# Neighbour sums of the third layer begun in the last expert steps, biases split in columns, column sums on VectorE

## The edit

Of the third layer's sums, those of tiles 0 to 6 get a PSUM bank each and are begun in the steps in which the expert pipeline empties, for the source tiles that are normalised by then; the last source tile's terms follow when it is there, and tiles 7 to 9 are summed whole between later tiles. The tiles' inner and outer products are put in another order, with two banks and two buffers for the hidden columns. The products with a column of ones go; VectorE sums the transposed tiles instead. Biases are loaded as 128 partitions of 4 columns, cut there by GpSimd and put in rows by nine small transfers, between the loads of `wA` and `wB`. The first dense product stands behind group 2, no longer 4, and waits for `wA` alone. `x3_tile` is the former loop body, unchanged.

```diff
-DENSE_AT = 4
+DENSE_AT = 2
...
+SUM_BANKS = (3, 4, 1, 5, 0, 6, 7, 5, 0, 6)
+EARLY = 7
...
-        bias_f = [xres, ups, row]
-        bias_cut = diag[:, :, :].rearrange("p h n -> p (h n)").bitcast(BF16)[:, 0:3 * D].rearrange("p (i n) -> p i n", i=3)
+        bias_c = diag[:, 0, 0:3 * FC].rearrange("p (i j) -> p i j", i=3)
+        bias_cut = diag[:, 1, 0:9 * FC // 2].bitcast(BF16).rearrange("p (r i j) -> p r i j", r=3, i=3)
 
         def cols(bank):
             return ps[:, bank, 0:FC * ROWS].rearrange("p (c n) -> p c n", n=ROWS)
 
         psAgg, psTr, psQ = cols(0), cols(1), cols(3)
+        psSum = [cols(b) for b in SUM_BANKS]
+        psU = [cols(3), cols(4)]
+        hidden_cols = (colB, diag[:, 0:FC, :])
...
             sp.dma_start(dst_i, a["dst"].rearrange("(g e) -> g e", e=EG)).then_inc(edges_in, 16)
+            for i, n in enumerate(("bl0", "bl1", "b2")):
+                sp.dma_start(bias_c[:, i, :], a[n].rearrange("(p j) -> p j", j=FC)).then_inc(bias_in, 16)
             x_tiles = a["x"].rearrange("(t p) n -> p t n", p=ROWS)
             sp.dma_start(regA[0:ROWS, 0:2, :], x_tiles[:, 0:2, :]).then_inc(x_first, 16)
-            for i, n in enumerate(("bl0", "bl1", "b2")):
-                for p in (0, 32, 64):
-                    sp.dma_start(bias_f[i][p:p + 1, :], a[n].rearrange("(o n) -> o n", o=1)).then_inc(bias_in, 16)
             sp.dma_start(wA[:, :, :], w_view(a["Wl0T"])).then_inc(sage0_in, 16)
-            sp.dma_start(wB[:, :, :], w_view(a["Wr0T"])).then_inc(sage0_in, 16)
+            sp.wait_ge(bias_cut_set, 4)
+            sp.wait_ge(bias_zero, 1)
+            for r in range(3):
+                for i in range(3):
+                    sp.dma_start(biases[32 * r:32 * r + 1, i, :], bias_cut[:, r, i, :]).then_inc(bias_set, 16)
+            sp.dma_start(wB[:, :, :], w_view(a["Wr0T"])).then_inc(sage0_own_in, 16)
             sp.dma_start(regA[0:ROWS, 2:TILES, :], x_tiles[:, 2:TILES, :]).then_inc(x_in, 16)
...
-            nc.gpsimd.memset(adj[:, ZERO_DVE + ZERO_ACT:SLOTS, :], 0.0).then_inc(adj_zero, 1)
...
-            g.wait_ge(adj_zero, 3)
-            g.wait_ge(bias_in, 16 * 9)
-            for i in range(3):
-                for p in (32, 64):
-                    last = nc.gpsimd.tensor_copy(bias_cut[p:p + 1, i, :], bias_f[i][p:p + 1, :])
-            last.then_inc(bias_cut_set, 1)
-            g.wait_ge(bias_zero, 1)
-            for i in range(3):
-                nc.gpsimd.tensor_copy(biases[0:1, i, :], bias_f[i][0:1, :]).then_inc(bias_set, 1)
+            g.wait_ge(bias_in, 16 * 3)
+            nc.gpsimd.tensor_copy(bias_cut[:, 0, :, :], bias_c).then_inc(bias_cut_set, 1)
             g.wait_ge(bias_cut_set, 1)
-            for i in range(3):
-                nc.gpsimd.tensor_tensor(biases[32:33, i, :], bias_f[i][32:33, :], bias_cut[32:33, i, :], ALU.subtract
-                                        ).then_inc(bias_set, 1)
-                last = nc.gpsimd.tensor_tensor(bias_f[i][64:65, :], bias_f[i][64:65, :], bias_cut[64:65, i, :], ALU.subtract)
-            last.then_inc(bias_cut_set, 1)
+            nc.gpsimd.tensor_tensor(bias_c, bias_c, bias_cut[:, 0, :, :], ALU.subtract).then_inc(bias_cut_set, 1)
             g.wait_ge(bias_cut_set, 2)
-            for i in range(3):
-                last = nc.gpsimd.tensor_copy(bias_cut[64:65, i, :], bias_f[i][64:65, :])
-            last.then_inc(bias_cut_set, 1)
+            nc.gpsimd.tensor_copy(bias_cut[:, 1, :, :], bias_c).then_inc(bias_cut_set, 1)
             g.wait_ge(bias_cut_set, 3)
-            for i in range(3):
-                nc.gpsimd.tensor_tensor(biases[64:65, i, :], bias_f[i][64:65, :], bias_cut[64:65, i, :], ALU.subtract
-                                        ).then_inc(bias_set, 1)
-
-            g.wait_ge(bias_set, 9)
+            nc.gpsimd.tensor_tensor(bias_cut[:, 2, :, :], bias_c, bias_cut[:, 1, :, :], ALU.subtract
+                                    ).then_inc(bias_cut_set, 1)
+            nc.gpsimd.memset(adj[:, ZERO_DVE + ZERO_ACT:SLOTS, :], 0.0).then_inc(adj_zero, 1)
...
-            def gin(t):
+            def gin_sum(t):
                 act.wait_ge(n_agg, t + 1)
-                nc.scalar.copy(colA[:, :, :], psAgg).then_inc(n_aggT, 1)
+                if t >= 1:
+                    act.wait_ge(n_u, t)
+                nc.scalar.copy(colA[:, :, :], psSum[t]).then_inc(n_aggT, 1)
+
+            def gin_relu(t):
                 act.wait_ge(n_u, t + 1)
+                if t >= 2:
+                    act.wait_ge(n_dense, t - 1)
                 for c in range(FC):
-                    last = nc.scalar.activation(colB[:, c, :], psQ[:, c, :], ACT.Relu, bias=b1c[:, c:c + 1])
+                    last = nc.scalar.activation(hidden_cols[t % 2][:, c, :], psU[t % 2][:, c, :], ACT.Relu,
+                                                bias=b1c[:, c:c + 1])
                 last.then_inc(n_uT, 1)
 
             act.wait_ge(b1_in, 64)
-            gin(0)
-            with act.Fori(1, TILES) as t:
-                gin(t)
-                x4_T(t - 1)
+            gin_sum(0)
+            for t in range(TILES):
+                if t + 1 < TILES:
+                    gin_sum(t + 1)
+                gin_relu(t)
+                if t >= 2:
+                    x4_T(t - 2)
+            x4_T(TILES - 2)
             x4_T(TILES - 1)
...
-            with v.Fori(0, TILES) as t:
+            def x3_tile(t):
...
-            v.wait_ge(x4_tr, TILES + FREE)
-            nc.vector.tensor_scalar(meanc[:, :], ps[:, 4, 0:FC], 1.0 / NODES, None, ALU.mult).then_inc(r_mean, 1)
+            def tile_sums(t):
+
+                v.wait_ge(x4_trT, t + 1 + FREE)
+                nc.vector.tensor_reduce(tile_sum[:, ds(t, 1), :].rearrange("p t c -> p (t c)"),
+                                        x4T[:, :, ds(t * ROWS, ROWS)], X, ALU.add).then_inc(x4_sum, 1)
+
+            x3_tile(0)
+            with v.Fori(1, TILES - 1) as t:
+                tile_sums(t - 1)
+                x3_tile(t)
+            x3_tile(TILES - 1)
+            tile_sums(TILES - 2)
+            tile_sums(TILES - 1)
+
+
+            v.wait_ge(x4_sum, TILES)
+            nc.vector.tensor_reduce(meanc[:, :], tile_sum[:, :, :].rearrange("p t c -> p c t"), X, ALU.add
+                                    ).then_inc(r_mean, 1)
+            v.wait_ge(r_mean, 1)
+            nc.vector.tensor_scalar(meanc[:, :], meanc[:, :], 1.0 / NODES, None, ALU.mult).then_inc(r_mean, 1)
...
-                    pe.wait_ge(sage0_in, 32)
+                    pe.wait_ge(sage0_in, 16)
...
+                    if i == 2:
+                        pe.wait_ge(sage0_own_in, 16)
...
-                        pe.wait_ge(bias_set, 9)
+                        pe.wait_ge(bias_set, 16 * 9)
...
+            def sum_term(t, f, k, i, counts, stop=False):
+                return mm(psSum[t][:, f, :], xA[0:ROWS, k, i, 128 * f:128 * f + 128],
+                          counts(k)[0:ROWS, t * ROWS:(t + 1) * ROWS], start=False, stop=stop)
+
+            def gin_part(t, ks, fs=range(FC)):
+
+                for f in fs:
+                    if 0 in ks:
+                        for i in range(2):
+                            mm(psSum[t][:, f, :], xA[0:ROWS, t, i, 128 * f:128 * f + 128], ident_h[0:ROWS, 0:ROWS],
+                               start=f == i == 0, stop=False)
+                    for k in ks:
+                        for i in range(2):
+                            sum_term(t, f, k, i, adj_h)
+
+            def gin_end(t):
+
+                for f in range(FC):
+                    sum_term(t, f, TILES - 1, 0, adj_h)
+                with pe.If(large == 1):
+                    for f in range(FC):
+                        for k in range(TILES):
+                            for i in range(2):
+                                sum_term(t, f, k, i, adj_l)
+                for f in range(FC):
+                    last = sum_term(t, f, TILES - 1, 1, adj_h, stop=f == FC - 1)
+                last.then_inc(n_agg, 1)
...
+                drained = t - TILES + 1 if isinstance(t, int) else 0
...
+                if drained == 2:
+                    gin_part(2, range(7))
+                    pe.wait_ge(ln3_done, 8 + FREE)
+                    gin_part(3, range(8))
                 if there(t - 3):
                     up(t - 3)
+                if drained == 1:
+                    pe.wait_ge(ln3_done, 7 + FREE)
+                    pe.wait_ge(f_qT, TILES + FREE)
+                    gin_part(0, range(7))
+                    pe.wait_ge(f_simS, 2 * TILES + FREE)
+                    gin_part(1, range(7))
+                elif drained == 2:
+                    pe.wait_ge(s1_aggT, TILES + FREE)
+                    gin_part(4, range(8))
+                    for n in range(3):
+                        gin_part(n, (7,))
+                elif drained == 3:
+                    gin_part(5, range(8), (2, 3))
+                    pe.wait_ge(ln3_done, 9 + FREE)
+                    for n in range(6):
+                        gin_part(n, (8,))
```

(72 more changed lines are left out.)

## What the kernel has to compute

```python
x = x + L0_gnn(layernorm(x))   # two SAGE layers: mean over neighbours @ Wl.T + bl + x @ Wr.T, relu
x = x + L0_ffn(layernorm(x))   # product-key experts: top 16 of 256 keys in each of 8 heads, gelu, softmax weights
# third graph layer
h = layernorm(x)
u = h + segment_sum(h[send], rec, num_segments=1250)
x = x + (relu(u @ W1 + b1) @ W2 + b2)
# routed attention: the column mean of layernorm(x) picks one of three parameter sets
z = layernorm(x)
logits = relu(z.mean(axis=0) @ r_w1 + r_b1) @ r_w2 + r_b2
x = x + gqa(z, *params[argmax(softmax(logits))])
```

## Where the time went without the edit

| stretch of the span, us | what runs there | TensorE busy, us | VectorE busy, us | granted clock |
|---|---|---|---|---|
| 0 to 60 | edges, first counts and dense products | 30.4 | 50.9 | 1.00 |
| 60 to 120 | counts and dense products | 60.0 | 59.8 | 1.00 |
| 120 to 200 | rest of the dense products, first sums | 80.0 | 42.2 | 0.98 |
| 460 to 500 | experts, the last full steps | 25.9 | 38.6 | 0.87 |
| 500 to 540 | experts, the last tiles | 18.4 | 16.0 | 0.76 |
| 540 to 580 | third layer | 35.6 | 4.2 | 0.99 |

### Its profile

How to read it: one execution, slowest core, us unless ns; L and a number is a source line. 1 busy time by engine, 2 the same in 40 slices (tenths; PEclk the granted TensorE clock), 3 DMA queues, 4 the chain that set the end, 5 groups by cost and what they waited for, 6 DMA issues and landing times.

```text
span 1163.7 us, 22900 instructions
## 1 busy us (share of the span) xinstructions
PE 1022.6 (88%) x7934; PEld 759.9 (65%) x7934; DVE 692.5 (60%) x1937; ACT 438.5 (38%) x1001; POOL 195.6 (17%) x339
## 2 busy tenths in 40 slices
PE   2799999989999999645999976999999999999997
PEld 1344555756666666434777756994777877777785
DVE  7999825199999999970111112330666666666663
ACT  3334421123444444452111111331545655455452
POOL 6300000034555554441000000000000000000000
PEclk9999999999999999878999987999999999999999
DMA  5500010000000000200000006410000000000000
GB/s 158 117 1 1 1 55 1 10 10 10 10 9 9 9 9 9 82 1 1 1 0 0 0 1 145 89 26 19 1 10 0 9 9 9 9 9 9 3 6 18
DMA packets 22483, 25.51 MB, mean 22 GB/s; under 512 B 9389, under 2 KB 13741, under 8 KB 22432
## 3 DMA queue, kind: packets, MB, share of 16 engines
q1 hardware_dynamic: 22432, 24.82, 8.1%
HBM read 18.42 MB, written 2.56 MB: 18 GB/s over the span
## 4 chain that ended last, share of the span: by engine, by line
PE 71%; DVE 15%; ACT 6%; issue 5%; DMA 1%; POOL 1%; DVEq 1%; SPq 0%; ACTq 0%; POOLq 0%
PE ps L1593 13%; PE ps L1586 13%; PE ps L1831 6%; PE ps L1816 6%; PE ps L1562 5%; PE ps L1606 4%; PE ps L1791 4%; PE ps L1519 3%; PE ps L1510 3%; PE ps L1792 3%; PE ps L1475 3%; DVE nmax L1408 3%; PE ps L1663 2%; ACT adj L988 2%; DVE i L1265 2%
## 5 line engine op out<-in xcount | busy, mean ns | idle before, releaser
L988 ACT ACTIVATE adj<-ps,nmax 125x226 f32<-125x226 f32 (+3 forms) x160 | 123.7, 778 | 143.7 <-DVE nmax L1408 75.9
L1408 DVE TENSOR_REDUCE nmax<-ps 125x1 f32<-125x1250 f32 x80 | 115.7, 1446 | 36.0 <-PE ps L1792 33.9
L1816 PEld LDWEIGHTS ps<-ident,adj 125*125 125x125 f32 x800 | 119.3, 189 | 17.6 <-issue 0.7
L1816 PE MATMUL ps<-ident,adj 125*125 125x125 f32 x800 | 128.8, 276 | 0.7 <-DVE regB L1424 0.3
L1586 PE MATMUL ps<-wD,colB 128*125 128x512 f32 x240 | 110.2, 602 | 18.4 <-ACT colB L941 12.2
L1346 DVE TENSOR_TENSOR xs<-xs,ps 125x512 f32 x10 | 6.9, 687 | 140.2 <-PE ps L1488 140.2
L1586 PEld LDWEIGHTS ps<-wD,colB 128*125 128x125 f32 x240 | 43.2, 187 | 70.6 <-issue 50.4
L1791 PE MATMUL ps<-adj,regA 128*125 128x512 f16 (+2 forms) x240 | 86.3, 360 | 2.8 <-ACT adj L988 2.7
L737 POOL COPY adj<-rinv 125x512 f32<-125x512 f32 x10 | 6.2, 616 | 453.8 <-DVE rinv L1446 453.8
L1792 PE MATMUL ps<-adj,regA 128*125 128x512 f16 (+2 forms) x240 | 81.7, 341 | 0.0
L1265 DVE FIND_INDEX8 i<-v,work 125x8 uint32<-125x256 f32 x160 | 63.9, 417 | 0.0
(11 more groups left out here) (256 smaller groups left out, 2177.8 us busy)
## 6 DMA issues: line engine op xcount, KB each, us to landing
xres<-in_x SPq DMA_DIRECT2D x10, 250.0 KB
adj<-adj SPq DMA_DIRECT2D x8, 312.5 KB, 5.6
out_x<-adj SPq DMA_DIRECT2D x10, 250.0 KB
regA<-in_x SPq DMA_DIRECT2D x1, 2000.0 KB
regA<-adj SPq DMA_DIRECT2D x4, 312.5 KB, 4.0
wA<-in_Wl0T SPq DMA_DIRECT2D x1, 1024.0 KB, 9.3
wB<-in_Wr0T SPq DMA_DIRECT2D x1, 1024.0 KB, 13.7
wC<-in_Wl1T SPq DMA_DIRECT2D x1, 1024.0 KB, 27.7
```

The lines of the kernel that those rows point to most:

```text
L988: nc.scalar.activation(probs[h % 2][:, lo:hi], psScore(h % 2)[:, lo:hi], ACT.Exp, bias=nmax[0:ROWS, h:h + 1], accum_out=psum_p[0:ROWS, i, ...
L1408: nc.vector.tensor_reduce(nmax[0:ROWS, h:h + 1], psScore(h % 2), X, ALU.max, negate=True).then_inc(a_max, 1)
L1816: last = tr(psTP[bank][:, ROWS * (k - lo):ROWS * (k - lo + 1)], probs[h % 2][:, ROWS * k:ROWS * (k + 1)], idr)
```

## Forecast, written ahead of the run

The prediction took TensorE to set the order in the third layer and GpSimd's bias cuts to delay the start. It summed 1166.6 - 38 (third layer) - 12 (start) = 1116 us, range 1106 to 1130.

## Timing with the edit

Run time went down by 4.6%.

| | kernel before | kernel after |
|---|---|---|
| median, us | 1165.94 (1163.91 to 1167.04) | 1111.90 (1109.97 to 1113.84) |
| span of the profiled execution, us | 1163.7 | 1111.8 |

The ratio is 0.9542, with a 95% interval of 0.9524 to 0.956: 54.0 us faster by the medians, 51.9 us by the spans. The time lies inside the predicted range.

What follows compares the result with a forecast made beforehand.

Steps and rivals of the forecast that it cites:

- The third layer: Third layer: early sums, overlapped products and dropped column-sum products save some 52 us, 38 us after deductions.
- A tile: Third layer, per tile: inner product 3.74 us, outer with bias about 4.1, transposes 0.6; roughly 8.5 us, against 14.91.
- The three whole sums: Third layer: the three tiles whose sums are not moved ahead cost 16 us for their sums.
- the expert chain: Last expert steps: both second products queue behind sums, at a clock below full at first; 4 us deducted.
- sums that still run when the last normalised tile arrives: Passage from the expert steps to the third layer: moved sums not finished by then; 5 us deducted.
- filling and emptying: Third layer: filling and emptying the pipeline of inner and outer products; 3 us deducted.
- VectorE's column sums: End of the third layer: VectorE's sums, in place of the dropped column-sum products; 2 us deducted.
- The start: First normalised tile waits 21.42 us for GpSimd's bias cuts; dense products can begin near 28, not 43.85; 12 us gained.
- That the start's gain carries through to the later stages: From the first dense products TensorE is full to the second stage, so the 12 us should carry through.
- The way to end slower that the prediction named: Low-clock sums delay the last expert tiles, reordered weight loads eat the start's gain; 1175 us, chance of slower 0.03.

## Afterwards

### Why the prediction was right

Main cause: most of the 54.0 us come from TensorE's neighbour sums of the third layer, which moved out of that layer, where TensorE idled 1.2 us of a tile's 14.91, into the last expert steps, where it was busy 44.3 of 80 us. With the same sums put back behind the last normalised tile, and all else as after the change, the kernel took 1142.09 us instead of 1111.90: 30.2 us. A further 9.3 us come from the start; with the start of before put back alone it took 1121.15 us. The rest of the third layer's gain comes from the order of the products and the dropped products with ones, less what new stalls cost. The prediction had this mechanism right, and the start's mechanism wrong.

**The third layer, predicted at 38 us; measured 41.3 us by the two traces and 44.7 by the medians (54.0 less 9.3 for the start).** In four versions with the same code for it, the stage took 115.3 to 119.2 us, and the trace of the kernel after is the longest of them. The terms:

- A tile was forecast at 8.5 us for its two products and transposes, and measured at 7.88 us; before it was 14.91, with the sums in it. The three whole sums were forecast at 16 us and add 4.7 us each, 14 in all. With each outer product put right behind its own inner product, the period was 9.24 us, and TensorE waited 1.09 us for relu in front of the outer product. This was measured on a version with a single branch in place of seven (see the fourth term), whose time went from 1104.75 to 1118.07 us. Of these 13.3 us some 12 are the order, which hides ScalarE's copy and relu: the ratios to the kernel before give 12.2, and the traces 11.6 without a stretch that ran at a lower clock in one of them.
- The prediction took 4 us for the expert chain, held up by sums queued ahead of its second products. It was 1.0 us: the last of these products starts 9.6 us earlier than before, where the start alone gave 10.6. The sums filled TensorE's idle time, and its granted clock rose from 0.75 to 0.94 between 500 and 527 us. The two groups of expert products of the tile before the last took 3.81 us instead of 5.68 and 1.98 instead of 3.41.
- It took 5 us for sums that still run when the last normalised tile arrives. That tile was ready at 527.92 us and the sums, closing terms (the products with this last source tile) among them, ended at 529.24: 1.3 us.
- It took 3 us for filling and emptying. This term was mis-sized: behind the last normalised tile, the filling met stalls of 2.30, 1.14, 2.90 and 0.65 us between the closing terms of the seven tiles. Each tile's closing terms hold a branch that skips 80 products. Behind the stalls came a second inner product at a granted clock of 0.52 (near 1.2 GHz), which took 7.5 us and 3.78 without the stalls. With one branch in place of seven, 7.2 us came back (1104.75 us). The prediction had no mechanism for it.
- VectorE's column sums were forecast at 2 us at the end. From the end of the last tile's transposes to the scaled mean it was 1.8 us (640.97 to 642.75 us), where the kernel before took 0.2. The products with ones that they replace took 1.00 us of TensorE per tile in the trace of the kernel before; no run puts those back alone, so their share, about 10 us, is an estimate.

The over-sized deductions and the stalls cancelled in part, and that the whole came within 4.1 us of the median is luck to this extent.

Added up, 30.2 us for the moved sums, about 12 for the order, about 10 for the products with ones (the estimate above), less 7.2 for the stalls and 1.6 for VectorE's end, make some 43 us, beside the 44.7 measured. Each measured term is uncertain by 2 to 3 us, and they come from versions that differ in their branches, so the agreement says only that no large term is missing.

**The start, predicted at 12 us, measured at 9.3 us by the run without it and at 10.6 us by the traces.** The size was near, but the step behind it failed, so the near size is luck in part. The prediction said that the first normalised tile, which waited 21.42 us for GpSimd, held back the dense products. In the kernel before that tile was finished at 37.40 us, and the first dense work began at 42.47, directly behind the last count product of group 4 (the groups are numbered from 0). What had held it were the counts, the products that TensorE makes of VectorE's one-hot rows: five one-hots on VectorE took 2.5 to 4.3 us for each of the first four groups, beside GpSimd's cuts of the biases, and 1.33 us in the kernel after. The Trainium skill, SBUF — State Buffer, section "Who interferes with whom", says that VectorE and GpSimd share one pair of ports, which an instruction takes whole, and lists tensor_scalar among those that can take it; the trace agrees, with 4.32 us against 1.33.

With the biases in columns and the first dense product left behind group 4, five one-hots took 1.3 us from the first group on, the first dense product began at 35.51 instead of 44.03 us, and the kernel took 1116.49 us, 4.7 less than with the whole old start (1121.15). In neither was the normalised tile the last to come. Only for the new place, behind group 2, would it have been: the kernel before had counted that group by 35.7 us, and the tile was there at 37.40.

With the first tile scaled ahead of the cuts, and the cuts as before, the kernel still took 1115.22 us, and its first layer's sums began 5.9 us late: one-hots of up to 5.49 us, and 3.70 us of waiting for the second tile's scale. How these two divide the loss stays open. The earlier place of the first dense product is worth 4.6 us of the 9.3 by the medians (1116.49 less 1111.90) and 2.6 by the ratios.

**That the start's gain carries through to the later stages.** It did: with the start of before, the first layer's sums begin 10.75 us later and the last tile is normalised 10.6 us later.

**The way to end slower that the prediction named (1175 us, with the expert tiles held back and the reordered weight loads eating the start's gain).** Its delays were there only in part. The nine small transfers put `wB` 9 us later in the queue and its first product shows no wait for it; the sums held the expert chain by 1.0 us.

### What to carry to other kernels

Work for an engine that idles in a pipeline's last steps can be begun there if it has buffers of its own; price it by the idle time in those steps. Here the expert chain beside it lost only 1.0 us, while the granted clock was 0.94 instead of 0.75. When two or more waits end near each other, look at what the instruction directly in front did and when each wait was over: the longest wait on the profile's page need not be the one that ended last. Where short pieces of work, each with a branch that skips a long body, are put one behind the other, try one branch ahead of them all; it was worth 7.2 us here.

### What the runs showed of the hardware

- TensorE stalled where skipped branch bodies of 80 products stood with only 8 products between them: 6.99 us in four stalls for seven branches (5.9 to 7.3 us in five versions), 3.15 and 3.28 us in one stall for one branch over all seven bodies, and nothing where 80 products stood ahead of a branch. The instruction queue moved 5 packets of some 16 KB in 20 us with seven branches and 3 with one. The Trainium skill, Runtime: NRT & Kernel Launch, section "Instruction fetch mechanics", says that code is fetched ahead in sequence in blocks of 16 KiB, and that a taken branch to a block that is not there yet waits for its fetch; the traces agree in the packets' size and in the stalls of 0.65 to 3.15 us. The link from one packet to one stall was not measured.
- Those stalls cost more than their length: behind the third of them the granted clock was 0.52, near the lower level of 1.2 GHz, from 542 to 551 us. How long it stayed low differed from one profile to another of the same code in this stretch: the second inner product took 7.50, 6.15, 6.05, 4.96 and 4.94 us in five of them, against 3.78 without those stalls. A single stall was followed by either clock: after one of 3.15 us it was 1.00, and after one of 3.28 us it was 0.59 for 7.5 us.
- VectorE's one-hots (`tensor_scalar`, five of 125 x 460) took 1.33 us alone and 2.5 to 5.5 us beside GpSimd instructions that each work on one partition. In the version that scales the first tile ahead of the cuts, the one-hots of the first two groups kept their 1.3 us, and the two cuts beside them took 4.54 us instead of 1.32.
